# Attention, layer norms and two experts in one software pipeline: scores and transposed scores share four PSUM banks

**Profile.** How to read it: one execution, slowest core, us unless ns; L and a number is a source line. 1 busy time by engine, 2 the same in 40 slices (tenths; PEclk the granted TensorE clock), 3 DMA queues, 4 the chain that set the end, 5 groups by cost and what they waited for, 6 DMA issues and landing times. The chain is left out here.

```text
span 1335.6 us, 27843 instructions
## 1 busy us (share of the span) xinstructions
PE 1253.3 (94%) x9884; PEld 804.0 (60%) x9884; DVE 1007.1 (75%) x1862; ACT 685.8 (51%) x1312; POOL 632.0 (47%) x706
## 2 busy tenths in 40 slices
PE   5779999999999999889999999999999999998997
PEld 3346666666666666666565666656656666665655
DVE  4778777777777776655565777988797798889888
ACT  3576666666666666554344443543443453444342
POOL 3245555555555555455455334334333533435775
PEclk8789999999999999999999999999999999999999
DMA  6432222222222232101000100010010003000132
GB/s 197 111 94 69 68 69 69 60 67 67 65 61 67 58 107 55 29 10 48 0 1 1 48 1 1 1 48 1 1 48 1 1 1 111 1 1 25 45 98 88
DMA packets 81963, 63.34 MB, mean 47 GB/s; under 512 B 7329, under 2 KB 76865, under 8 KB 81729
## 3 DMA queue, kind: packets, MB, share of 16 engines
q1 hardware_dynamic: 81856, 61.95, 16.6%
HBM read 44.99 MB, written 16.81 MB: 46 GB/s over the span
## 5 line engine op out<-in xcount | busy, mean ns | idle before, releaser
L1568 PE MATMUL bank<-h2h,gu_h 128*128 (+2 forms) x640 | 188.9, 295 | 18.5 <-DVE hf_e L1216 15.3
L1237 DVE TENSOR_REDUCE mx<-bank 128x4 f32<-128x1024 f32 x128 | 155.9, 1218 | 43.3 <-PE bank L1637 42.6
L1568 PE MATMUL bank<-h2h,gu_l 128*128 (+2 forms) x640 | 188.0, 294 | 0.0
L1568 PE MATMUL bank<-h2l,gu_h 128*128 (+2 forms) x640 | 188.0, 294 | 0.0
L714 POOL TENSOR_TENSOR kst<-q,qst 128x512 f16<-128x512 f32 x80 | 93.1, 1164 | 198.0 <-ACT qst L1018 198.0
L798 ACT ACTIVATE prob<-bank 128x1024 f32<-128x1024 f32 x128 | 130.4, 1019 | 99.6 <-PE bank L1653 99.5
L1946 PE MATMUL bank<-dn_h,qst 128*128 128x256 f16 x640 | 174.5, 273 | 1.4 <-DVE acc L1372 1.2
L1946 PE MATMUL bank<-dn_h,kst 128*128 128x256 f16 x640 | 174.4, 273 | 0.0
L1946 PE MATMUL bank<-dn_l,qst 128*128 128x256 f16 x640 | 174.4, 273 | 0.0
L562 POOL TENSOR_TENSOR hid_el<-hf_e,hid_eh 128x256 f16<-128x256 f32 x128 | 87.3, 682 | 151.2 <-ACT hid_eh L788 149.2
L1055 ACT ACTIVATE prob<-bank 128x512 f32<-128x512 f32 x80 | 47.9, 598 | 197.9 <-PE bank L1889 197.9
(11 more groups left out here) (233 smaller groups left out, 3297.4 us busy)
## 6 DMA issues: line engine op xcount, KB each, us to landing
qst<-q_scratch SPq DMA_DIRECT2D x96, 64.0 KB, 3.0
kst<-k_scratch SPq DMA_DIRECT2D x96, 64.0 KB, 3.1
xa<-in_x SPq DMA_DIRECT2D x16, 256.0 KB, 2.9
staged<-in_gate_t SPq DMA_DIRECT2D x8, 512.0 KB, 3.8
staged<-in_up_t SPq DMA_DIRECT2D x8, 512.0 KB, 4.7
staged<-in_down_t SPq DMA_DIRECT2D x8, 512.0 KB, 5.6
xr<-in_x SPq DMA_DIRECT2D x16, 256.0 KB, 2.7
residual<-xr SPq DMA_DIRECT2D x16, 256.0 KB, 2.2
```

The costliest lines, as they stand in the source:

```text
L1237: dve.tensor_reduce(mx[:, :, odd, col:col + 2].rearrange("p t i -> p i t"), bank[:, 0:2, :].rearrange("p i (t s) -> p i t s", t=TT), AX.X, ...
L1568: mm = pe.matmul(dst, w, a, start=(i == 0), stop=(i == len(terms) - 1))
```

**Timings so far.**

- measured, median of 3: 1340.12 us (1338.23 to 1343.28)
- the profiled execution: 1337.31 us, span 1335.6 us
- PE busy: 1253.3 us (94%)
- VectorE (DVE) busy: 1007.1 us (75%)
- ScalarE (ACT) busy: 685.8 us (51%)
- GpSimd (POOL) busy: 632.0 us (47%)
- stage one: from the start to about 600 us
- stretch 360 to 420 us: PE busy 56.68, DVE 45.57, ACT 41.09, POOL 31.27 of 60 us; granted clock 1.00
- stretch 0 to 60 us: PE busy 35.70 of 60 us; granted clock 0.80

**Task.**

```python
# x [16, 256, 256]; 16 heads of 16; 8 experts of width 512; float32
mod = (silu(c) @ wmod).reshape(16, 6, 1, 256)      # sa, ca, ga, sb, cb, gb
h = layernorm(x) * (1 + ca) + sa
qkv = h @ w_qkv.T + b_qkv
probs = softmax(q @ k.T / sqrt(16))                # per batch and head, 256 x 256
x = x + ga * ((probs @ v) @ w_o.T + b_o)
h = layernorm(x) * (1 + cb) + sb
w = top_p_weights(softmax(h @ router_w.T), 0.9)
for e in range(8):
    out = out + w[:, e] * ((silu(h @ gate_w[e].T) * (h @ up_w[e].T)) @ down_w[e].T)
x = x + gb * out
```

**Patch.** Scores now come in four groups of eight matmuls for a batch instead of eight of four, one in each even slot, and transposed scores likewise in each odd slot; both write banks 0 to 3 in turn, and each waits until the other's reader is done with them. The reductions and exponentials are 128x2048. Odd gate/up pieces write bank 4, which the weighted values also use, with waits between them; even pieces stay in bank 5. Weighted values are issued two groups at a time. The loop is unrolled on every engine, `xn2` shares the buffer of `xn1`, `k32` has a buffer of its own, and the order of work in the queues of PE, VectorE, ScalarE, GpSimd and SyncE is rearranged (that of PE is shown whole).

```diff
-        k32, aT = q32, hT
-        gate_s, gate_m = xn2[0:B, :, :], h2T[0:B, :, :]
+        xn2, aT = xn1, hT
+        gate_s, gate_m = at[0:B, :, :, :].rearrange("b k q c -> b k (q c)"), h2T[0:B, :, :]
...
-            if not isinstance(c.n, int) or c.n <= B or slot % 2 == 0:
-                return 5
-            return 4 if c.n == B + 3 else 0
-
-        def exp_pair(c, slot):
-
-            return (c.at(-1), slot - 4) if slot >= 4 else (c.at(-2), slot + 4)
-
-        def max_pair(c, slot):
-
-            return (c, slot - 3) if slot >= 3 else (c.at(-1), slot + 5)
-
-        def run_stage_one(engine, iteration):
-
-            for n in range(-1, 6):
-                iteration(Batch(n // 2, n % 2))
-            with engine.Fori(3, (B - 2) // 2) as half:
-                iteration(Batch(half, 0))
-                iteration(Batch(half, 1))
-            for n in range(B - 2, B + 4):
+            return 4 if slot % 2 else 5
+
+        def exp_group(c, slot):
+
+            return (c.at(-1), slot // 2 - 2) if slot >= 4 else (c.at(-2), slot // 2 + 2)
+
+        def max_group(c, slot):
+
+            return (c, slot // 2 - 2) if slot >= 4 else (c.at(-1), slot // 2 + 2)
+
+        def run_stage_one(iteration):
+
+            for n in range(-1, B + 4):
...
             def exponentials(c, slot):
-                b, pair = exp_pair(c, slot)
+                b, group = exp_group(c, slot)
                 if b.real:
 
-                    wait(act, s["scT_done"], PAIRS * b.n + pair + 1)
-                    if pair % 2 == 0:
-                        wait(act, s["pv_done"], GROUPS * b.n + pair // 2 - 1)
-                    r = 2 * (pair % 2)
-                    act.activation(prob[:, pair // 2 % 2, r:r + 2, :, :].rearrange("p a b c -> p (a b c)"),
-                                   bank[:, 2:4, :].rearrange("p a b -> p (a b)"),
+                    wait(act, s["scT_done"], GROUPS * b.n + group + 1)
+                    wait(act, s["pv_done"], GROUPS * b.n + group - 1)
+                    act.activation(prob[:, group % 2, :, :, :].rearrange("p a b c -> p (a b c)"),
+                                   bank[:, 0:4, :].rearrange("p a b -> p (a b)"),
                                    ACT.Exp, scale=1.0 / SS).then_inc(s["exp_done"], 1)
...
             def maxima(c, slot):
-                b, pair = max_pair(c, slot)
+                b, group = max_group(c, slot)
                 if b.real:
-                    wait(dve, s["sc_done"], PAIRS * b.n + pair + 1)
-                    if pair == 0:
+                    wait(dve, s["sc_done"], GROUPS * b.n + group + 1)
+                    if group == 0:
                         wait(dve, s["nmt_done"], b.n)
-                    odd, col = pair % 2, 2 * (pair // 2)
-                    dve.tensor_reduce(mx[:, :, odd, col:col + 2].rearrange("p t i -> p i t"),
-                                      bank[:, 0:2, :].rearrange("p i (t s) -> p i t s", t=TT),
+                    odd, col = group % 2, 4 * (group // 2)
+                    dve.tensor_reduce(mx[:, :, odd, col:col + 4].rearrange("p t i -> p i t"),
+                                      bank[:, 0:4, :].rearrange("p i (t s) -> p i t s", t=TT),
...
 
+                if not first_time(q, B + 3):
+                    second_share(b4)
                 maxima(q, 4)
-                route(route_sum)
                 turned(b2, 1)
...
 
                 turned_back(b2, q, 1)
-                maxima(q, 5)
-                if not first_time(q, B + 3):
-                    second_share(b4)
+                route(route_order)
                 gated_piece(q, 5)
...
-                    if which == 5:
-                        wait(pe, s["hfe_ready"], CHUNKS * a.n + i - (1 if isinstance(c.n, int) and (c.n, slot) > (B + 1, 0) else 0))
-                    else:
-                        pe.wait_ge(s["max_done"], PAIRS * B)
-                        wait(pe, s["hfe_ready"], CHUNKS * a.n + i - 1)
-                        if which == 4:
-                            pe.wait_ge(s["tq_ready"], KD * B)
+                    wait(pe, s["hfe_ready"], CHUNKS * a.n + i - 1)
+                    if slot in (1, 5) and c.at(-2).real:
+                        wait(pe, s["tq_ready"], KD * c.at(-2).n + slot // 4 + 1)
...
             def scores(c, slot):
 
-                b, pair = max_pair(c, slot)
+                b, group = max_group(c, slot)
+                other, behind = exp_group(c, slot - 1) if slot else exp_group(c.at(-1), 7)
                 if b.real:
-                    if pair == 0:
+                    if group == 0:
                         wait(pe, s["qe_ready"], 2 * (b.n + 1))
                         wait(pe, s["kh_ready"], b.n + 1)
-                    wait(pe, s["max_done"], PAIRS * b.n + pair)
-                    odd, k, half = pair % 2, pair // 4, pair // 2 % 2
+                    wait(pe, s["max_done"], GROUPS * b.n + group)
+                    if other.real:
+                        wait(pe, s["exp_done"], GROUPS * other.n + behind + 1)
+                    odd, k = group % 2, group // 2
                     for t in range(TT):
-                        for i in range(2):
-                            rows = slice(VW * (2 * half + i), VW * (2 * half + i + 1))
+                        for i in range(4):
+                            rows = slice(VW * i, VW * (i + 1))
                             mm = pe.matmul(bank[:, i, t * S:(t + 1) * S],
                                            qe[rows, b.par, odd, k, t * P:(t + 1) * P], kh[rows, b.par, k, :],
-                                           start=True, stop=True, tile_position=(VW * (2 * half + i), 0))
+                                           start=True, stop=True, tile_position=(VW * i, 0))
                     mm.then_inc(s["sc_done"], 1)
 
             def scores_transposed(c, slot):
 
-                b, pair = exp_pair(c, slot)
+                b, group = exp_group(c, slot)
+                other, behind = max_group(c, slot - 1)
                 if b.real:
-                    if pair == 0:
+                    if group == 0:
                         wait(pe, stack_in[b.par], 12 * 16 * (b.half + 1))
                         wait(pe, nm_in[b.par], 32 * (b.half + 1))
-                    wait(pe, s["exp_done"], PAIRS * b.n + pair)
-                    for t in range(TT):
-                        for odd in range(2):
-                            rows = slice(64 * odd, 64 * odd + STACK + 1)
-                            mm = pe.matmul(bank[:, 2 + odd, t * S:(t + 1) * S],
-                                           kst[rows, b.par, pair, t * P:(t + 1) * P], qst[rows, b.par, pair, :],
-                                           start=True, stop=True)
+                    wait(pe, s["exp_done"], GROUPS * b.n + group)
+                    if other.real:
+                        wait(pe, s["max_done"], GROUPS * other.n + behind + 1)
+                    for pair in (2 * group, 2 * group + 1):
+                        for t in range(TT):
+                            for odd in range(2):
+                                rows = slice(64 * odd, 64 * odd + STACK + 1)
+                                mm = pe.matmul(bank[:, 2 * (pair % 2) + odd, t * S:(t + 1) * S],
+                                               kst[rows, b.par, pair, t * P:(t + 1) * P], qst[rows, b.par, pair, :],
+                                               start=True, stop=True)
                     mm.then_inc(s["scT_done"], 1)
...
-            def weighted_values(b, group):
-
+            def weighted_values(c, group):
+
+                b = c.at(-2)
                 if b.real:
-                    wait(pe, s["exp_done"], PAIRS * b.n + 2 * (group + 1))
+                    wait(pe, s["exp_done"], GROUPS * b.n + group + 1)
                     if group == 0:
                         wait(pe, s["v_ready"], TT * (b.n + 1))
                         if first_time(b, 0):
                             pe.wait_ge(s["modv_ready"], 4)
                     if group % 2 == 0:
                         wait(pe, s["tq_ready"], KD * b.n + group // 2)
+                        piece_before, i = piece_of(c, 3) if group else piece_of(c.at(-1), 7)
+                        if piece_before.real:
+                            wait(pe, s["hfe_ready"], CHUNKS * piece_before.n + i + 1)
...
-                scores_transposed(q, 0)
                 scores(q, 0)
                 gate_up_piece(q, 0)
-                weighted_values(b2, 1)
+                weighted_values(q, 0)
+                weighted_values(q, 1)
                 ln2_transposed()
                 q_or_k(0)
 
                 scores_transposed(q, 1)
-                scores(q, 1)
                 gate_up_piece(q, 1)
+                router()
                 q_or_k(1)
                 if first_time(q, 0):
 
                     wait(pe, s["wmod_rest_in"], 16)
                     modulation(1)
                     gates()
-                router()
-
-                scores_transposed(q, 2)
+
```

(122 more changed lines are left out.)

40 lines of the change are left out of this document (4 added, 36 removed).

**After the run.** The edit saved 3.8% of the run time.

The changed kernel takes 1289.3 us (1287.9 to 1291.0), the kernel before 1339.4 us in the same comparison: a ratio of 0.9622, with a 95% interval of 0.9598 to 0.9645. It is 50 us faster. The profiled executions, one of each kernel, have spans of 1289.2 and 1335.6 us, 46.4 us apart. PE stands for TensorE in all that follows, and PEld for its weight loads.

What follows compares the result with a forecast made beforehand. TensorE's queue was taken to bound stage one. Savings up to 4 us an iteration, less 1 us, gave 3 us over about 13 iterations, 39 us, less some 3 us at the edges: 1304 us, between 1284 and 1334 us.

Steps and rivals of the forecast that it cites:

- What bounds the kernel: Stage one: TensorE's queue is the bound, an iteration takes 34.8 us, and PE idles little beside two recurring waits.
- The size of the grouping: TensorE's queue in stage one: half as many score groups save 1.3 us an iteration, fewer changes of kind some 0.8 us.
- fewer changes of kind: TensorE's queue: four fewer groups of transposed scores and four fewer interruptions by weighted values save some 0.8 us an iteration.
- The waits: Stage one: two gate/up banks and the earlier second share can take away most of 1.9 us of PE waiting an iteration.
- the price of sharing four banks: Score banks shared in turn: readers just fit, a few tenths lost where VectorE is late; 1 us an iteration taken back.
- Unrolling: The hardware loop: unrolling it on its own moves nothing much.
- The edges: Where weight preparation and drain rule: some 3 us of the 39 us gain is lost.
- The way to the other side: Reductions queue behind gated pieces, PE stalls 1 us in four slots: about 1347 us; slower by over 0.5%, chance 0.10.

**Why the prediction was right on direction and too small mainly in one term.**

- **What bounds the kernel: right.** The prediction took TensorE's (PE's) queue as the bound in stage one, at 34.8 us for an iteration of its pipeline, one batch, estimated from the number of reductions in 300 us. The starts of an instruction that comes once an iteration give 35.1 to 35.2 us before and 30.9 us after, and PE then is busy in 30.86 of 31.00 us.
- **The main cause.** PE's queue got shorter by 4.2 us in each full iteration, in two nearly equal parts, which make 4.0 us of it. About 2.1 us is waiting that went, with a second bank for the gate/up pieces, an earlier place in VectorE's queue for the second expert's share (adding its weighted output, which frees the bank that a projection needs), the unrolled loop and a new queue order. About 1.9 us is time that score work held the queue: each slot now has one kind of it in eight matmuls on four banks, not both kinds in four matmuls on two banks each. Sixteen groups of 0.32 us became four of 0.33 and four of 0.54 us, 1.6 us less, and weighted values issued in twos save 0.3 us.
- **What undoing the grouping showed, and what not.** With the small groups put back, and the second gate/up bank, the earlier share and the unrolled loop kept, the kernel took 1341.7 us instead of 1289.3 us, 0.3% above the kernel before (ratio 1.0027, interval 1.0013 to 1.0041). Of the 3.1 us that its iteration is longer, 1.6 us is queue time, and 1.1 us is a wait that isn't the grouping's: the copy of the negated maxima stood behind two copies of the keys in SyncE's queue, went out 0.9 to 2.0 us late, and the transposed scores waited for it. Without that wait the iteration would be some 33 us and the kernel some 1327 us, an estimate (1.1 us off each of about 13 iterations) that was not run. So the whole gain was gone in that kernel, but in a full iteration the grouping makes some 2.1 of the 4.2 us by this estimate.
- **The size of the grouping: right.** It was put at 1.3 us for scores and 0.8 us for fewer changes of kind, 2.1 us together. The traces give 1.2 us for the scores, 0.4 us for the transposed scores and 0.3 us for weighted values: 1.9 us. The Trainium skill, TensorEngine Tiling, Key Properties (under Tiling Modes), says that changing the tiling mode drains TensorE while tiles of one mode run independently. The trace agrees with both: at a change of kind PE's weight loads stand idle 0.21 us, so that the next starts 0.31 us after the last where like loads start 0.11 us apart, and eight matmuls on four row groups held the queue no longer (0.33 us) than four on two (0.32 us). The prediction set the idle 0.21 us against the step of 0.11 us and so put 0.1 us on a change of kind; a change costs 0.2 us by these starts, but the transposed scores gave back a part, as eight of them need 0.22 us more than four.
- **The waits: right.** Gate/up pieces waiting for their one bank, and a projection waiting for the second expert's share, were put at 1.9 us an iteration, the idle time of PE, and were forecast to go mostly; 0.2 us is left. By the starts of the weight loads they had cost 2.4 us, of which 0.3 us is left, so this term was a little small too. Either comes back when its cure is taken away: with all pieces in one bank the kernel took 1320.9 us (2.2 us more an iteration), with the share moved back 1301.5 us (0.7 us more).
- **The term that was wrong: the price of sharing four banks.** The prediction took back 1 us an iteration for places where a reduction of 2.3 us or an exponential of 1.9 us would end too late for PE. Both durations were right (2286 and 1877 ns), and the price was 0: from 200 to 500 us no score matmul waits for a reader of the other kind. From the end of one group in PE's queue to the start of the next lie 2.7 to 5.2 us of other work, and the reader in between ended in time each time. In every iteration one reduction did so with only 0.3 us to spare, so the fear was near the mark. With the price at 0, an iteration lost 4.2 us and not 3, and the last 13 intervals 50.7 us and not 39. The measured time lies 15 us below the forecast of 1304 us, and the term makes 13 us of that.
- **Smaller terms.** Unrolling was said to move nothing much. By itself it took the kernel before from 1338.4 to 1335.7 us, but 0.8 us off each full iteration, of which 0.6 us is less waiting for VectorE (1.8 us instead of 2.4). So a part of the 2.1 us of waits may be the loop's. The edges were put at 3 us of lost gain; in the profiled executions they lost 4.3 us.
- **The way to the other side** was that reductions queue behind gated pieces until PE stalls 1 us in four slots. It didn't come with the order as made. That misplaced work can cost this much is shown by a kernel that had small groups again in queues fitted to long ones: PE waited 26.6 us from 200 to 500 us, though for another reason (the maxima came late), and it took 1381.8 us.
- **The undone parts don't add.** Grouping, bank and share undone one at a time cost 52, 32 and 12 us, 96 in all, for a gain of 50. Each was undone in a queue order that fits the whole change, and so each figure may hold some misfit (the late copy is an estimated 14 of the 52 us). With one bank PE waited for it 21.4 us in 300, with short groups and the old order 9.7 us; whether the long groups or the order make the difference was not separated.
- **What stays open.** Two orders were tried for the small groups, 1381.8 and 1341.7 us. A kernel with small groups and the copy of the maxima ahead of the keys' was not run; it would test the estimate of 1327 us. The 1.6 us of queue time don't depend on the order. How the 2.1 us of waits divide among the second bank, the earlier share, the loop and the order is open as well.

**What to carry to other kernels.**

Where TensorE's queue is the bound, count how often it changes between kinds of matmul, and read from the timeline what a short group of packed matmuls holds it for: if twice the work in a group costs the same 0.33 us, make the groups as large as the banks allow, and let two kinds share the banks in turn. Then look whether PE has enough other work between them for the longer readers, and see whether the producer that sits beside them needs a second bank in the same step (here the kernel was 31.6 us slower without it). A queue order is fitted to one size of groups: undoing a part of such a change without refitting the order measures the misfit (1381.8 us), and not the part. The order of the DMA issues belongs to it: with the rest refitted (1341.7 us), a copy that stood behind two others still cost 1.1 us an iteration.

**What the runs showed of the hardware beyond what was expected.**

The order of packed matmuls within a group didn't matter. Eight score matmuls with neighbours on different row groups showed 0.40 us from first start to last end, with neighbours on the same rows 0.41 us. They had been expected to take five steps of 0.11 us instead of two.

A wait can be followed by a lower clock, and then it costs more than its length. In the kernel with small groups whose queue places didn't fit (1381.8 us), PE idled for 1.73 us, and then the matmuls of the next gate/up piece started 0.21 us apart instead of 0.11, and took 0.42 us instead of 0.27:

```profile
368.85 0.27 PE L1564 MATMUL bank<-dn_h,hid_el 128*128 128x256 f16 x1
370.85 0.40 PE L1645 MATMUL bank<-qst,kst 49*128 49x256 f16 x4 [1.73 <-issue]
...
374.94 0.42 PE L1564 MATMUL bank<-h2h,gu_h 128*128 128x256 f16 x1
375.15 0.42 PE L1564 MATMUL bank<-h2l,gu_h 128*128 128x256 f16 x1
375.36 0.42 PE L1564 MATMUL bank<-h2h,gu_l 128*128 128x256 f16 x1
...
375.99 0.27 PE L1564 MATMUL bank<-h2h,gu_h 128*128 128x256 f16 x1
376.10 0.27 PE L1564 MATMUL bank<-h2l,gu_h 128*128 128x256 f16 x1
```

The stretch of 10 us around it, and the next, in the view by stretches (its length, the busy us of PE, PEld, DVE, ACT and POOL with the instructions of each, then the granted clock, the DMA share and GB/s):

```profile
366.00:376.00 10.00, 6.95 (x65) 3.98 (x65) 5.58 (x11) 3.41 (x7) 2.44 (x4) 0.83 0.29 81
376.00:386.00 10.00, 10.00 (x97) 7.42 (x95) 7.35 (x15) 6.30 (x13) 5.32 (x9) 1.00 0.11 30
```

The granted clock is 0.83 in the mean there and 1.00 behind it; the doubled step is the lower of its two levels, 1.2 GHz, and the single step the upper, 2.4 GHz. These levels are those that the Trainium skill, TensorE: Matmul & The Clock Gate, names in the section What's actually happening, and the steps of 0.21 and 0.11 us agree with them.

But the same wait didn't always bring it. Here are two iterations of this kernel, each with such a wait near its start (1.74 and 1.73 us):

```profile
256.60:292.60 36.00, 32.67 (x344) 22.96 (x342) 26.38 (x59) 23.21 (x47) 18.32 (x28) 1.00 0.25 63
```

```profile
330.20:367.90 37.70, 34.39 (x345) 23.69 (x344) 26.43 (x60) 23.20 (x47) 18.42 (x28) 0.95 0.22 61
```

The lower clock cost 1.6 us an iteration here (37.6 us instead of 36.0). Three iterations from 184 to 292 us kept the clock at 1.00, the four behind them had 0.95 in the mean. What decides between them stays open. The tail of stage one in the changed kernel may show the same: in the 20 us from 538.4 us its clock is 0.83 with PE busy 14.98 of 20 us, where the kernel before kept 1.00 with 16.63 busy in the stretch that answers to it. That may be a part of the 3.9 us given back there; no run tests it.
